# Decoder layer with hierarchical linear attention: order of the opening, of the end of self attention, and of the first quad's scaling

**Profile.** The page is one execution under the profiler, slowest core; times in us unless marked ns, Lnnn a source line. Parts: engine busy times, 40 slices in busy tenths (PEclk is TensorE's granted clock), DMA queues, the critical chain, the costliest instruction groups (busy, mean ns, idle before and its releaser), DMA issues. The chain is left out here.

```text
span 1789.6 us, 48945 instructions
## 1 busy us (share of the span) xinstructions
PE 1659.9 (93%) x19942; PEld 802.0 (45%) x19942; DVE 1277.5 (71%) x2414; ACT 814.5 (46%) x981; POOL 587.1 (33%) x926
## 2 busy tenths in 40 slices
PE   6899999999999789999999999999999999898557
PEld 3566666666666423343343333433433434234224
DVE  5667677677774577888878889788788888842004
ACT  2334343343342215656556656565466565561103
POOL 3535545554552454316034043060250420000002
PEclk8999999999999859999999999999999999998879
DMA  7000000000000130211111202211112121438995
GB/s 258 3 4 3 3 3 3 3 3 3 3 33 3 36 93 25 86 57 44 59 57 48 92 32 78 67 44 59 57 44 81 36 74 60 192 116 344 420 419 217
DMA packets 66062, 146.04 MB, mean 82 GB/s; under 512 B 12320, under 2 KB 36128, under 8 KB 58176
## 3 DMA queue, kind: packets, MB, share of 16 engines
q1 hardware_dynamic: 65296, 142.34, 21.9%
q10 hardware_dynamic: 560, 0.72, 0.2%
HBM read 92.43 MB, written 7.86 MB: 56 GB/s over the span
## 5 line engine op out<-in xcount | busy, mean ns | idle before, releaser
L1716 DVE TENSOR_REDUCE mx<-cpsV 128x1 f32<-128x512 f32 x1024 | 652.9, 685 | 114.2 <-PE cpsV L1428 93.7
L1625 ACT ACTIVATE w<-cpsA 128x1024 f32<-128x1024 f32 x512 | 496.3, 1021 | 253.6 <-PE cpsA L1489 248.5
L1428 PE MATMUL cpsV<-w 96*128 96x512 bf16 x1024 | 332.5, 394 | 29.0 <-DVE mx L1716 16.1
L1489 PE MATMUL cpsA<-w 99*128 99x512 bf16 x1024 | 272.3, 381 | 5.8 <-ACT w L1603 3.4
L1450 PE MATMUL cacc<-w 128*32 128x512 f32 x2048 | 273.3, 606 | 0.4 <-ACT w L1625 0.4
L472 PE MATMUL psA<-w 128*128 128x512 f32 x512 | 257.9, 627 | 8.3 <-DVE WT L1105 3.5
L1428 PEld LDWEIGHTS cpsV<-w 96*128 96x128 bf16 x1024 | 85.3, 98 | 308.8 <-DVE mx L1716 227.5
L1683 POOL TENSOR_TENSOR crstd<-cmv,mhalf 128x4 f32<-128x4 f32 x8 | 8.2, 1019 | 579.9 <-DVE cmv L1791 579.9
L772 ACT COPY w<-psA 128x1024 f32<-128x1024 f32 x64 | 64.8, 1013 | 233.4 <-PE psA L472 233.4
L1489 PEld LDWEIGHTS cpsA<-w 99*128 99x128 bf16 x1024 | 93.8, 97 | 135.3 <-ACT w L1625 10.9
L890 POOL TENSOR_TENSOR VP<-V,VPF 128x128 f32<-128x128 f32 (+2 forms) x256 | 130.1, 540 | 44.4 <-PE psA L485 39.8
(11 more groups left out here) (232 smaller groups left out, 2202.3 us busy)
## 6 DMA issues: line engine op xcount, KB each, us to landing
w<-in_w SPq DMA_DIRECT2D x56, 1024.0 KB, 16.4
w<-w SPq DMA_DIRECT2D x189, 128.0 KB, 2.3
w<-w SPq DMA_DIRECT2D x189, 64.0 KB, 2.0
w<-in_ctxT SPq DMA_DIRECT2D x8, 1024.0 KB, 5.2
w<-in_xT SPq DMA_DIRECT2D x8, 512.0 KB, 6.4
x_tok<-in_x SPq DMA_DIRECT2D x8, 512.0 KB, 9.7
w<-in_w SPq DMA_DIRECT2D x8, 512.0 KB, 17.2
out_y<-w SPq DMA_DIRECT2D x16, 256.0 KB, 2.3
```

The costliest lines, as they stand in the source:

```text
L1428: nc.tensor.matmul(out, Qst[q // 2][0:ROWS, hh, g * P:(g + 1) * P], Kst[q // 2][0:ROWS, hh, half * BANK:(half + 1) * BANK], start=True, st ...
L1489: last = nc.tensor.matmul(out[:, n * T:(n + 1) * T], Kst[q // 2][0:ROWS + 3, hh, chunk * P:(chunk + 1) * P], Qst[q // 2][0:ROWS + 3, hh, : ...
L1625: nc.scalar.activation(Pr[:, (2 * s + pp) % 4, :], src, ACT.Exp, scale=CA_SCALE).then_inc(act_evac, 1)
L1716: nc.vector.tensor_reduce(mx[:, q % 2, row, k % 2:k % 2 + 1], full(m[k]), AX_X, ALU.max).then_inc(dve_evac, 1)
```

**Old kernel.**

- median of 3 runs: 1792.65 us (1788.92 to 1797.26)
- the profiled execution: 1791.35 us, span 1789.6 us
- mean granted clock of TensorE: 0.965
- busy: TensorE, VectorE, ScalarE, GpSimd: 93%, 71%, 46%, 33%
- self attention, cross attention (from the trace): to about 629 us, from about 629 us

**Reference program.**

```python
# self attention, 16 heads, keys of 64, values of 16
dt = softplus(x @ Wdt.T + dt_bias);  g = -exp(A_log) * dt
Lam = softplus(Lp * (x @ Wdl.T))                 # 12 levels per head
cg = cumsum(g, axis=1)
decay = exp(where(tri, cg[t] - cg[s], -1e30))
Wmat = (Q @ K.T) * S**-0.5 * decay * Lam[level(t, s)]
x = layernorm(x + layernorm(Wmat @ V @ Wout.T + x) * ln_g + ln_b)
# cross attention, 16 heads of 16
attn = softmax(q(x) @ k(ctx).T * 16**-0.5)
x = layernorm(x + attn @ v(ctx) @ Wo.T + bo)
# experts: softmax over tokens, top 8 tokens of each expert
merged = einsum(tokens[top8], vals);  o = gelu(merged @ w1) @ w2
x = layernorm(x + scatter_add(o * vals))
```

**Modification.** Three orders are changed; no operation is added or dropped, and no data or buffer changes. In the prologue, VectorE evaluates seven of the nine steps of the level polynomial, then the first instructions of the time steps (`time_steps`, split off from `decay_sums`), then the other two steps, then `level_factors`, and then the rest of `decay_sums`, `spread_sums` and `block_factors`. In the tail of self attention, the transposes of x1 move to the end of turn 0, the query projection to the end of turn 1, and both key projections with the values to the end of turn 3, behind the output projection. In cross attention, `outputs` is split: the first quad is scaled in step 9 and turned in step 12, where both stood before.

```diff
--- before.py
+++ after.py
@@ -87,12 +87,13 @@
     return nc.vector.scalar_tensor_tensor(out=out, in0=x, scalar=-1.0, in1=x, op0=ALU.mult, op1=ALU.min)
 
 
-def log1p_poly(eng, acc, u):
+def log1p_poly(eng, acc, u, first=0, last=None):
 
     c = _log1p_coefficients()
-    eng.tensor_scalar(acc, u, c[0], None, ALU.mult)
-    eng.drain()
-    for ck in c[1:]:
+    if first == 0:
+        eng.tensor_scalar(acc, u, c[0], None, ALU.mult)
+        eng.drain()
+    for ck in c[max(first, 1):last]:
         eng.scalar_tensor_tensor(out=acc, in0=acc, scalar=ck, in1=u, op0=ALU.add, op1=ALU.mult)
         eng.drain()
 
@@ -137,7 +138,7 @@
 STACKED = 16 * 2 * len(Q_PARTS)
 X1T, PROJECT_V1, PROJECT_Q, PROJECT_O, NORM = 0, 1, 4, 4, 7
 PROJECT_K, X2T, COPY_X2, GATE, GATE_MAX, GATE_EXP, TOP8, TOP8_T, PICK, PICK_T = (7, 12), 9, 10, 10, 12, 14, 20, 21, 28, 29
-PROJECT_V0, LAST_OUTPUTS = 20, 27
+PROJECT_V0, LAST_OUTPUTS, SCALE_OUTPUTS = 20, 27, 9
 BEHIND_JOBS = (PROJECT_V1 + 1, PROJECT_K[0] + 1)
 
 
@@ -273,7 +274,7 @@
     return (p if now else None) if p >= 0 else (p + PAIRS if prev else None)
 
 
-CROSS_JOBS = {0: ["cq"], 2: [("ck", 0)], 3: [("ck", 1), "cv"]}
+CROSS_JOBS = {0: ["x1T"], 1: ["cq"], 3: [("ck", 0), ("ck", 1), "cv"]}
 
 
 def sa_jobs(section):
@@ -284,7 +285,6 @@
         return ["dl", ("v", 0)], v
     for i in range(PAIRS if now else 4):
         a += [("state", i)] * (sa_pair(section, i, 2) is not None)
-        a += ["x1T"] * (i == 0 and section == "tail")
         a += [("qk", i)] * now
         a += ["yT"] * (i == 2 and prev)
         a += [("ktok", i)] * (sa_pair(section, i, 1) is not None)
@@ -300,6 +300,7 @@
 SA_ACT = Lane({s: sa_jobs(s)[0] for s in SECTIONS}, ACT_SLOTS)
 SA_DVE = Lane({s: sa_jobs(s)[1] for s in SECTIONS}, DVE_SLOTS)
 SCALE = S ** -0.5
+BEFORE_STEPS = 7
 ZERO = len(_log1p_coefficients())
 POOL_POLY = {2: (0, 2)}
 DVE_POLY = (2, {4: (2, 5), 5: (5, 9)})
@@ -618,8 +619,6 @@
                     one, two = sa_pair(sec, i, 1), sa_pair(sec, i, 2)
                     if two is not None:
                         states(i, two)
-                    if sec == "tail" and i == 0:
-                        cross_tokens()
                     opening = sec == "first" and i == 1
                     if opening:
                         transpose_sums()
@@ -675,11 +674,12 @@
                             last.then_inc(dve_full, 1)
                     if sec == "tail":
                         if i == 0:
+                            cross_tokens()
+                        if i == 1:
                             cross_queries()
-                        if i == 2:
+                        if i == 3:
                             pe.wait_ge(ca.ctx_loaded, 16)
                             cross_keys(0)
-                        if i == 3:
                             cross_keys(1)
                             pe.wait_ge(ca.wv_loaded, 16)
                             cross_values()
@@ -766,8 +766,6 @@
                     if steps and sa_pair(sec, i, 2) is not None:
                         nc.scalar.copy(Mst[:, 1:16, :], full(("state", i))[:, HD:16 * HD].rearrange("q (s c) -> q s c", c=HD)
                                        ).then_inc(act_evac, 1)
-                    if sec == "tail" and i == 0:
-                        nc.scalar.copy(ca.x1T[:].rearrange("p k t -> p (k t)"), full("x1T")).then_inc(act_evac, 1)
                     if now:
                         nc.scalar.copy(QK[:, i % 4, :], full(("qk", i))).then_inc(act_evac, 1)
                     if i == 2 and prev:
@@ -800,6 +798,8 @@
                     if i == 6 and nxt:
                         decays()
                     if sec == "tail" and i == 0:
+                        nc.scalar.copy(ca.x1T[:].rearrange("p k t -> p (k t)"), full("x1T")).then_inc(act_evac, 1)
+                    if sec == "tail" and i == 1:
                         cross_whole("cq", 0)
                     if sec == "tail" and i == 6:
                         cross_whole(("ck", 1), 2)
@@ -1062,13 +1062,16 @@
                         nc.vector.tensor_scalar(CF[:, g, n], upper[:, g, :, level], SCALE, None, ALU.mult)
                     dve.drain().then_inc(lam_used, 1)
 
-                def decay_sums():
+                def time_steps():
 
                     dve.wait_ge(dt_full, 1)
                     nc.vector.tensor_scalar(dt_z, bank(0), dtb[:, 0:1], None, ALU.add)
                     nc.vector.memset(ones, 1.0)
                     dve.drain()
                     negated_abs(nc, dt_g, dt_z).then_inc(dt_abs, 1)
+
+                def decay_sums():
+
                     dve.wait_ge(dt_exp, 1)
                     log1p_poly(nc.vector, dt_g, dt_u)
 
@@ -1084,12 +1087,15 @@
                     nc.vector.memset(ca.zero[:], 0.0)
                     dve.wait_ge(level_loaded, 16 * 3)
                     dve.wait_ge(expz, 1)
-                    log1p_poly(nc.vector, lam[:].rearrange("p g h l -> p (g h l)"), ul[:])
+                    lamf = lam[:].rearrange("p g h l -> p (g h l)")
+                    log1p_poly(nc.vector, lamf, ul[:], 0, BEFORE_STEPS)
                     dve.wait_ge(dt_loaded, 16 * 3)
+                    time_steps()
+                    log1p_poly(nc.vector, lamf, ul[:], BEFORE_STEPS)
+                    level_factors()
                     decay_sums()
                     dve.wait_ge(cgt_ready, 1)
                     spread_sums()
-                    level_factors()
                     block_factors()
                     dve.wait_ge(zeroed, 3)
                     dve.wait_ge(dec_ready, 1)
@@ -1738,13 +1744,18 @@
                         dve.drain().then_inc(nmt_ready, 1)
                         dve.nop().then_inc(dve_evac, 1)
 
+                def outputs(bb, q):
+
+                    scale_outputs(bb, q)
+                    turn_outputs(bb, q)
+
                 def take_outputs(bb, q):
 
                     dve.wait_ge(av_done, (bb * QUADS + q + 1) * KT)
                     nc.vector.transpose(byq[q % 2][:].rearrange("p c s -> p (c s)"), acc[:]).then_inc(acc_evac, 1)
                     dve.drain()
 
-                def outputs(bb, q):
+                def scale_outputs(bb, q):
 
                     t = byq[q % 2]
                     nc.vector.reciprocal(rec[:], t[:, :, 1])
@@ -1752,6 +1763,10 @@
                     nc.vector.tensor_tensor(t[:, :, 0:BLK:2], t[:, :, 0:BLK:2], rec[:].unsqueeze(2).broadcast_to([P, KT * 2, HD]),
                                             ALU.mult)
                     dve.drain()
+
+                def turn_outputs(bb, q):
+
+                    t = byq[q % 2]
                     dve.wait_ge(o_moved[q % 2], bb * 32 + (q // 2 + 1) * 16)
                     nc.vector.transpose(byd[q % 2][:], t[:].rearrange("p c s -> p (c s)")).then_inc(o_ready, 1)
                     dve.drain()
@@ -1807,7 +1822,7 @@
                             if sec == "mid":
                                 dve.wait_ge(l_moved, b * (16 * G))
                             if now:
-                                outputs(b, 0)
+                                turn_outputs(b, 0)
                             nc.vector.max(m8[:], L[:])
                             dve.drain()
                             nc.vector.tensor_scalar(nm8[:], m8[:, 0:1], -1.0, None, ALU.mult).then_inc(l_ready, 1)
@@ -1832,8 +1847,10 @@
                             nc.vector.tensor_copy(sh.mT[:, :, :, bass.ds(b - 1, 1)].rearrange("p k e o -> p k (e o)"),
                                                   full("mT")[:, 0:KD * P].rearrange("p (k e) -> p k e", k=KD)[:, :, 0:E]
                                                   ).then_inc(dve_evac, 1)
+                    if now and s == SCALE_OUTPUTS:
+                        scale_outputs(b, 0)
                     if sec == "first" and s == GATE_MAX:
-                        outputs(b, 0)
+                        turn_outputs(b, 0)
                     if now and s == TOP8:
                         outputs(b, 1)
                     if sec == "last" and s == LAST_OUTPUTS:
```

**Estimate beforehand.** TensorE was taken as busy 93% of the span, with each edit acting where something else holds it. The terms +0.4 - 7.5 - 3.5 summed to about -10.6 us, hence 1782 us, range 1774 to 1791 us.

**After the run.** New time over old: 0.9955, so close to no change.

The median of 19 runs is 1785.68 us (1781.24 to 1791.04) against 1790.70 us for the kernel before in the same sessions. The ratio of the two is 0.9955, with a 95% interval of 0.9942 to 0.9967: faster by 0.45%, about 8 us by the ratio and 5 us by the two medians. Of the 19 executions of the kernel before, 5 took 1797.15 to 1798.78 us; none of the kernel after took more than 1791.04. The profiled executions stand further apart, 1789.6 and 1779.5 us of span; a part of that turned out to be chance, as the experiments show.

The account below looks back on a forecast made before the run.

Parts of the forecast that it names:

- Step on cross attention: Cross attention: moving reciprocal and scaling, about 0.8 us, from VectorE's full step 12 to step 9 with idle time gives -3.5 us.
- the 6.4 us of eight batches at 0.8 us: Cross attention: upper gain if all eight batches save up to 0.8 us; half was taken, as TensorE needs most of a step.
- way to the other side: Key parts and stacking transfers set self attention's end, step 9 scaling delays TensorE's next bank, opening shifts 1.7 us or more: 1798 us.
- Step on the end of self attention: End of self attention: output projection ahead of key projections, x1 transposes and queries later; last normalising pass ends near 621, -7.5 us.
- the walk through the new order: End of self attention: new order with before's durations; transposes of Y move from 601.9 to about 597, first layer norm gains about 8 us.
- Step on the opening: Opening: decay sums and decays come about 1.7 us later behind the level factors, 1.4 of it slack, so +0.4 us.

**Why the forecast of about 10.6 us less was too large, and right in direction.**

**The main cause** of the gain is the first quad's scaling in step 9 of cross attention. With it alone the kernel ran at 0.9973 of the kernel before (0.9955 to 0.9990), 4.8 of the whole change's 8.1 us (1.8 to 8.1 by the interval). In step 12 VectorE turns, searches the gate's maxima and replaces values while TensorE needs banks from it; two instructions less there shorten the stretch from step 8 to 16 of a middle batch from 28.98 to 28.32 us, and in step 9 they cost nothing, since leaving them out altogether gave the same 28.32.

**How near the sum came** is in part luck. The end of self attention was to give 7.5 us and gave 2.1 by time when it was changed alone; the scaling gave 4.8 alone instead of 3.5, and the opening 0.5, which is no difference that can be told, instead of costing 0.4. The time of 1785.68 us lies in the range, but 0.45% falls in the outcome within 0.5%, which had a chance of 0.38 against the 0.57 for more.

**Step on cross attention, forecast -3.5 us: the right mechanism, slightly undersized.** I had halved the 6.4 us of eight batches at 0.8 us. What is measured: six middle batches gain 0.66 each, and the first loses 0.76, as its step 9 has no gap: there the delay of TensorE's next bank that I had named as a way to the other side did come about, with a wait of 0.59 us. The last batch took 30.4 and 30.7 us with the scaling in step 9 and 31.5 to 32.5 without, but 31.6 with the scaling left out, so what it gains is not settled. From the first to the last turning of the stage it is 4.1 us less in the two traces (904.19 to 900.12 us). A middle batch gives 0.66 and not the 0.91 us by which the two instructions held up VectorE, because TensorE's own work then sets the pace. The halving had no ground in a row, and it hid the first batch, which goes the other way.

**Step on the end of self attention, forecast -7.5 us: this step failed.** The mechanism was there: the transposes of Y come sooner in the section, and VectorE no longer waits for the output sums (2.88 and 1.03 us in the trace before). But the walk through the new order put these transposes at about 597, which is 14.6 us after the load of the key weights, 4.9 sooner than before; measured is 17.8, 1.7 sooner. Counted from the same load, the first layer norm was to gain 8 us and gained 4.3, the end of the stage 7.5 and gained 3.5. That the transposes started at 597.60, near the forecast's 597, is chance: the section itself began 2.5 us sooner.

The forecast named the durations of the kernel before for this walk. In that trace the query projection took 5.40 us, at half clock for most of it, right behind a gap of 1.61 us in TensorE's stream:

```profile
590.70 0.36 PE L535 MATMUL psV<-V,WT 32*32 32x16 f32 x19 [1.61 <-issue]
590.99 5.40 PE L585 MATMUL psA<-w 128*128 128x512 f32 x8
```

In all three kernels that have the projection late, it ran mostly at half clock, 5.2 to 6.4 us, behind TensorE's waits and a gap of 1.4 to 1.6 us in which it waited for nothing that the profile shows. As an estimate from these rows: 17.8 less a gap of 1.36 and less the 1.76 us between 5.46 and 3.70 is 14.6, the forecast's start. So the walk comes out only with full clock and without the gap; that it left out just these two is worked out, not on record. From the projection's end on VectorE runs almost without a gap to the end of the stage, so every microsecond of that counts.

The section also varied by itself with the old order, 43.3 to 46.2 us with the same instructions in this section, and the one trace that I had was the slowest of them. Against 42.7 us for the new order that is 0.6 to 3.5 us, on average 2.0; by time, with this part alone, 2.1 us, with an interval that includes nothing (0.9971 to 1.0005). What each half of the new order is worth stays open: each alone took 45.6 to 46.1 us, but at half clock in different places, and no run held the clock fixed. Open too is whether the late place itself brings the half clock: it fell on the projection in three of three traces there, and in two of five in the old place.

The Trainium skill's page "TensorE: Matmul & The Clock Gate" (Part 1: The HAM clock gate) says that the gate's monitor runs freely beside the kernel, so that the same kernel meets it differently from run to run. By that rule, the traces agree: in its old place the query projection took 3.70 us in three kernels and 5.40 us in two others.

**Step on the opening, forecast +0.4 us: the sum of its terms was about right, what follows from it was not.** The decays did end 1.8 us later against the start of the level polynomial, and the product that needs them started 0.4 us later in the trace of the whole change and not later with the opening alone. I stopped there. But with the later start the half clock that had followed TensorE's wait for the decays was spent inside the wait: pair 3's states began 45.7 and 46.3 us after the start of the level polynomial, against 47.0 to 48.1 in six kernels with the old prologue. With the opening alone the time was 0.9997 of before (0.9979 to 1.0015), so this is a reading of traces and not a measured gain.

**The strongest way to the other side**, the key parts and their transfers setting the end of the stage, did not come about: the stage still ended with the last normalising pass, and TensorE's first scores of cross attention began 0.45 us after it, against 0.46 before.

**What to carry to other kernels.**

Look for the steps in which an engine that is not the bottleneck runs without a gap while the bottleneck waits for its buffers, and move work out of them to a step where it idles; count each section of the loop by itself, since the first round may have no idle step (it lost 0.76 us here). The gain is bounded by what the bottleneck itself needs in that step (0.66 us of 0.91 here). Where an order is walked through a stretch in which TensorE waits, take the clock into the walk, and get the section's length from several traces before a difference between two is read as the effect of an edit.

**What the runs showed of the hardware that was not expected.**

The same multiply of VectorE (128x256 elements, two inputs) takes 0.43 us in step 12, where GpSimd is idle, and 0.80 us in step 9, beside GpSimd's splitting of the next batch's keys into parts. GpSimd's timeline after, around 933.81:

```profile
931.01 2.56 POOL L190 TENSOR_TENSOR w<-w 128x256 f32<-128x256 f32 x4
933.71 2.51 POOL L193 TENSOR_TENSOR w<-w,zero 128x256 bf16<-128x256 f32 x4
```

GpSimd's four additions beside it take longer too, 2.51 us against 2.32 in the trace before:

```profile
939.84 2.32 POOL L192 TENSOR_TENSOR w<-w,zero 128x256 bf16<-128x256 f32 x4
```

The Trainium skill's page "GPSIMD Engine Reference" (1. Specifications) says that GpSimd shares its way into SBUF with VectorE and contends with VectorE's instructions that have two SBUF inputs; the trace agrees, with 0.80 against 0.43 us. In the opening, the five masked products of the level factors took 3.55 us beside GpSimd and 1.02 us in the prologue's new place, where it was idle. An instruction's price in a new place is not always its price in the old one: here the moved multiply nearly doubled, and the middle batches' step 9 still had room for it.
